# Four semaphores for the parts, the sums' read-back on ACT's queue, the bias in one block, and one strip copy in four on DVE

**Trace summary.** The page is one execution under the profiler, slowest core; times in us unless marked ns, Lnnn a source line. Parts: engine busy times, 40 slices in busy tenths (PEclk is TensorE's granted clock), DMA queues, the critical chain, the costliest instruction groups (busy, mean ns, idle before and its releaser), DMA issues.

```text
span 2220.9 us, 39147 instructions
## 1 busy us (share of the span) xinstructions
PE 1724.5 (78%) x15168; PEld 737.5 (33%) x15168; DVE 1358.6 (61%) x1652; ACT 1061.5 (48%) x758; POOL 1020.8 (46%) x905
## 2 busy tenths in 40 slices
PE   3497878868798686877868788686986869878885
PEld 2242333323333232333323333232332323323332
DVE  5374756747477574765747567564764747657564
ACT  1354455535455453554534555454554535545453
POOL 2154444445355443554534444443553435544563
PEclk8798988989899897998989899898997989979897
DMA  4768888788888888888788798887888888887894
GB/s 96 181 179 198 205 200 217 194 194 206 195 206 220 196 201 190 204 210 204 203 197 198 191 214 210 193 215 181 205 217 189 191 191 207 208 195 196 198 250 117
DMA packets 224281, 436.46 MB, mean 197 GB/s; under 512 B 89214, under 2 KB 136751, under 8 KB 219951
## 3 DMA queue, kind: packets, MB, share of 16 engines
q1 hardware_dynamic: 207968, 408.27, 77.3%
q10 hardware_dynamic: 16128, 25.70, 3.5%
HBM read 336.06 MB, written 84.93 MB: 190 GB/s over the span
## 4 chain that ended last, share of the span: by engine, by line
issue 32%; POOL 29%; SPq 13%; DMA 10%; PE 7%; DVE 5%; ACT 3%; POOLq 0%; ACTq 0%; DVEq 0%
POOL folded L383 29%; DMA parts_dram<-parts 7%; SPq L318 6%; PE ybank L581 3%; SPq L288 3%; DVE prod L817 2%; SPq L258 2%; SPq L272 1%; DMA sums_dram<-osb 1%; DMA relu<-blocks 1%; PE ybank L523 1%; PE ybank L613 1%; ACT patches L449 1%; ACT blocks L459 1%; PE obank L592 1%
## 5 line engine op out<-in xcount | busy, mean ns | idle before, releaser
L383 POOL TENSOR_TENSOR folded<-prod 128x448 f32<-128x448 f32 x896 | 1009.1, 1140 | 1178.7 <-DVE prod L817 1178.5
L817 DVE TENSOR_TENSOR prod<-ybank,relu 128x896 f32<-128x896 f32 x896 | 960.8, 1090 | 379.9 <-PE ybank L581 312.7
L449 ACT ACTIVATE patches<-patches 64x1792 f16<-64x1792 f16 x448 | 745.4, 1708 | 514.0 <-DMA patches<-parts_dram 380.2
L581 PE MATMUL ybank<-patches,wspan 128*64 128x448 f16 x7168 | 863.6, 376 | 155.1 <-DVE prod L817 114.8
L581 PEld LDWEIGHTS ybank<-patches,wspan 128*64 128x64 f16 x7168 | 368.2, 114 | 674.3 <-issue 265.1
L592 PE MATMUL obank<-patches,wbias 128*32 128x448 f16 x3584 | 237.6, 390 | 118.5 <-ACT osb L437 118.5
L599 PE MATMUL obank<-folded,esum 128*32 128x448 f32 x1792 | 228.4, 583 | 1.5 <-POOL folded L383 1.5
L523 PE MATMUL ybank<-sgn,convw 128*128 128x448 bf16 x1008 | 205.1, 357 | 8.0 <-DVE prod L817 4.5
L613 PE MATMUL ybank<-back,blocks 128*128 128x128 f32 (+1 forms) x448 | 70.6, 310 | 168.7 <-ACT blocks L459 168.7
L829 DVE TENSOR_TENSOR xs<-ybank,xs 128x1024 f32<-128x1024 f32 (+1 forms) x64 | 61.9, 967 | 204.7 <-PE ybank L613 204.6
L592 PEld LDWEIGHTS obank<-patches,wbias 128*32 128x32 f16 x3584 | 79.2, 101 | 256.1 <-ACT osb L437 136.4
(11 more groups left out here) (92 smaller groups left out, 423.4 us busy)
## 6 DMA issues: line engine op xcount, KB each, us to landing
patches<-parts_dram SPq DMA_DIRECT2D x1232, 224.0 KB, 6.4
parts_dram<-parts SPq DMA_DIRECT2D x128, 256.0 KB, 2.8
xs<-x_dram SPq DMA_DIRECT2D x128, 196.0 KB, 5.0
sums_dram<-osb ACTq DMA_DIRECT2D x112, 224.0 KB, 5.7
rows<-sums_dram SPq DMA_DIRECT2D x112, 224.0 KB, 3.2
out_dram<-xs SPq DMA_DIRECT2D x128, 196.0 KB, 3.6
relu<-blocks SPq DMA_DIRECT2D x256, 49.0 KB
patches<-gb_dram SPq DMA_DIRECT2D x1, 784.0 KB
```

The source lines that it names most:

```text
L383: pool.tensor_tensor(folded[:, u % 8, :], prod[:, u % 2, 0, :], prod[:, u % 2, 1, :], ALU.add).then_inc(fold_done, 1)
L449: act.activation(X2[0:COPIED_ROWS, e % 2, at], X1[0:COPIED_ROWS, e % 3, at], ACT.Copy).then_inc(copied, 1)
L581: mm = pe.matmul(bank("unit", p, n)[64 * t:64 * t + 64, h, 0:N], wspan[0:STACK_ROWS[stack], stack, g, h, :], of_group(e, stack, g), start= ...
L817: dve.tensor_tensor(prod[:, u % 2].rearrange("m h (n c) -> m h n c", c=GC), bank("unit", p, n)[:, :, 0:N].rearrange("m h (n c) -> m h n c" ...
```

**Starting point.**

| what | value |
|---|---|
| PE busy | 1724.5 us (78%) |
| DVE busy | 1358.6 us (61%) |
| ACT busy | 1061.5 us (48%) |
| GpSimd busy | 1020.8 us (46%) |
| product on DVE, line 817, 896 times | 1090 ns each |
| strip copy on ACT, line 449, 448 times | 1708 ns each |
| PE's bias matmuls (L592) idle for ACT's gather | 118.5 us |
| PE's output transposes (L613) idle for `arrange` | 168.7 us |
| DMA, all queues | 436.46 MB, mean 197 GB/s |

**Computes.**

```
gn(v): 32 groups of 2 channels; (v - mean) / sqrt(var + 1e-5)
x = x + conv3x3(sign(gn(x)), sign(w)) * scale[channel]
# involution on y = gn(x)
r   = relu(batchnorm(w_reduce @ y + b_reduce))        # 16 channels
ker = w_span @ r + b_span                             # 49 taps x 16 groups, one 7x7 kernel per pixel and group
x = x + sum over (ki, kj) of pad(y)[ki:, kj:] * ker[ki, kj]
```

**Change tried.** Each quarter of the parts has a semaphore of its own, so that a quarter's transfer waits for the same quarter of the pair before and no more for the quarter before it. `rows` is issued from ACT's queue at the last unit of the next strip. The bias matmuls of both stacks stand after unit 6 (before: after units 5 and 6). The fourth copy of a strip, at unit 5, is made by DVE.

```diff
-SUMS_B, BIAS, SUMS_A = 3, (5, 6), 7
-COPY_AT = {0: 0, 1: 1, 4: 2, 5: 3}
+SUMS_B, BIAS, SUMS_A, ROWS_AT = 3, 6, 7, 7
+COPY_AT, DVE_COPY_AT = {0: 0, 1: 1, 4: 2}, {5: 3}
...
-        d_written = sem("d_written")
+        d_written = [sem(f"d_written{k}") for k in range(4)]
+        copied_dve = sem("copied_dve")
...
                 sp.wait_ge(low_done, 4 * p + k + 1)
-                if 4 * p + k > 0:
-                    sp.wait_ge(d_written, DWRITE * (4 * p + k))
+                if p > 0:
+                    sp.wait_ge(d_written[k], DWRITE * p)
...
-                sp.wait_ge(d_written, DWRITE * 4 * (e // E + 1))
+                for k in range(4):
+                    sp.wait_ge(d_written[k], DWRITE * (e // E + 1))
...
-                    if e > 0:
-                        rows(e - 1)
...
                 if 4 * p + k >= 2:
-                    act.wait_ge(d_written, DWRITE * (4 * p + k - 1))
+                    before = 4 * p + k - 2
+                    act.wait_ge(d_written[before % 4], DWRITE * (before // 4 + 1))
...
+            def rows(e):
...
+                act.wait_ge(sums_written, 16 * (e + 1))
+                if group > 0:
+                    act.wait_ge(arranged, group)
+                if e > 0:
+                    act.wait_ge(rows_in, 16 * e)
...
+                act.dma_start(U[32 * eo:32 * eo + 32].rearrange("m g y n -> m g (y n)"), src).then_inc(rows_in, 16)
...
+                    if n % GP == ROWS_AT and e > 0:
+                        rows(e - 1)
...
-                    pe.wait_ge(copied, JX * (e + 1))
+                    pe.wait_ge(copied, (JX - 1) * (e + 1))
+                    pe.wait_ge(copied_dve, e + 1)
...
-                    if i in BIAS:
-                        bias(e, BIAS.index(i))
+                    if i == BIAS:
+                        bias(e, 0)
+                        bias(e, 1)
...
+            def copy_high(e, j):
+                dve.wait_ge(first_in[e % 3], FIRSTLOAD * (e // 3 + 1))
+                if e >= 2:
+                    dve.wait_ge(y_ready, GP * (e - 1))
+                at = slice(COPY * j, COPY * (j + 1))
+                dve.tensor_copy(X2[0:COPIED_ROWS, e % 2, at], X1[0:COPIED_ROWS, e % 3, at]).then_inc(copied_dve, 1)
...
                     product(p, n)
+                    if n % GP in DVE_COPY_AT and E * p + n // GP + 1 < EALL:
+                        copy_high(E * p + n // GP + 1, DVE_COPY_AT[n % GP])
```

More of the change, by code:

```diff
@@ L268, in parts_out @@
                 sp.wait_ge(low_done, 4 * p + k + 1)
-                if 4 * p + k > 0:
-                    sp.wait_ge(d_written, DWRITE * (4 * p + k))
+                if p > 0:
+                    sp.wait_ge(d_written[k], DWRITE * p)
                 for l in range(2):
                     sp.dma_start(D[p % 2, l].rearrange("m (y h n) -> m y h n", y=2, h=4)[:, :, k, :],
-                                 Ev[:, l, k % 2]).then_inc(d_written, 16)
+                                 Ev[:, l, k % 2]).then_inc(d_written[k], 16)
             def plane(e, l, a):
@@ L297, in second_stack @@
                                  plane(e, l, a)).then_inc(second_in[e % 2], 16)
[L299 to L305, removed]
-                if e > 0:
-                    sp.wait_ge(rows_in, 16 * e)
-                src = bass.AP(tensor=G.tensor, offset=(e % 2) * 128 * N, ap=[[JY * 8, 32], [8 * N, 16], [1, JY * 8]])
-                sp.dma_start(U[32 * eo:32 * eo + 32].rearrange("m g y n -> m g (y n)"), src).then_inc(rows_in, 16)
             def spread(p):
@@ L367, in _ @@
                         load(p + 2)
-            rows(EALL - 1)
             store(pairs - 1)
@@ L450, in copy_high @@
                                ACT.Copy).then_inc(copied, 1)
+            def rows(e):
+                p, eo = e // E, e % E % 4
+                group = 2 * p + (e % E) // 4
+                act.wait_ge(sums_written, 16 * (e + 1))
[3 more added lines that the diff above has]
+                    act.wait_ge(rows_in, 16 * e)
+                src = bass.AP(tensor=G.tensor, offset=(e % 2) * 128 * N, ap=[[JY * 8, 32], [8 * N, 16], [1, JY * 8]])
+                act.dma_start(U[32 * eo:32 * eo + 32].rearrange("m g y n -> m g (y n)"), src).then_inc(rows_in, 16)
             def arrange(group):
@@ L470, in _ @@
                 relu(0, k)
-            for j in range(JX):
+            for j in range(JX - 1):
                 copy_high(0, j)
@@ L495, in _ @@
             gather(EALL - 1)
+            rows(EALL - 1)
             arrange(2 * pairs - 1)
@@ L845, in _ @@
                 low(0, k)
+            copy_high(0, 3)
             for p in range(pairs):
```

**After the run.** New time over old: 0.9453, so faster.

The changed kernel takes 2100.96 us (median of 4 runs, 2096.88 to 2101.81), the kernel before 2221.97 us in the same comparison. The ratio is 0.9453, 95% interval 0.9425 to 0.9482: some 121 us less. The profiled execution took 2100.19 us; its span is 2098.4 us.

A forecast was written before the change was run, and what follows sets the result against it. The prediction took the spread to bound the kernel where the change acts. About 150 us saved by its earlier start and some 20 us from side gains led to 2050 us, range 1990 to 2115.

The forecast's parts named there:

- The spread starts 10.1 us earlier, and fifteen pairs of that are 150 us: Spread start at about 1119.8 instead of 1129.96, transposes near 1136.3 instead of 1146.3; about 150 us over fifteen pairs.
- some stop would remain: At the output transposes, ready near 1136.3: TensorE would arrive at 1134.9, earlier without gather waits, so it still stops.
- The change takes both waits out of SP: In SP's queue: 26.1 us a pair for sums and 11.5 for parts go, so the spread starts 10.1 us earlier.
- First stacks are issued earlier, copies wait less, the gather has more room: Side gains on stacks, ACT's copies and the gather; with a higher clock 1 to 2 us a pair, some 20 us.
- The granted clock: Over the pair, 0.91 before: should rise with fewer stops, counted within the 1 to 2 us a pair.
- the fuller transfer queues of a shorter pair: DMA share 0.85 becomes about 0.93 in a pair of 122 us, so transfers land later; no time given.
- a product delayed: On DVE, busy 84 of 132.9 us: a fourth copy can delay a product; no time given.
- A slower kernel, at about 2260 us: ACT waits for sums (26.1 us a pair), delaying copies and gathers: 150 us lost plus some 40; slower by over 0.5%: 0.03.

The follow-up runs named there:

- the two queue edits: The kernel before with only the four semaphores and the read-back on ACT's queue, bias and copies as before: 2097.41 us, ratio 0.9420.

**Why the prediction was right, and where its sum was off.**

**The main cause.** SP held the next pair's spread (the 16 transfers that carry the reduced channels R) back because each quarter of the parts (the normalized images, which SP writes to DRAM in four quarters) waited for the quarter before it to land in DRAM, for no need of the data. With a semaphore for each quarter the last four parts transfers go out in 2.54 us instead of 12.79 (one pair of each trace), and the spread starts as the second relu ends instead of 12 us later (mean of twelve pairs). Since `arrange` (ACT's preparation of a pair's output) overwrites the memory that the spread reads, and TensorE's output transposes wait for `arrange`, that time lay on the path. With these semaphores as the only edit the kernel took 2081.28 us against 2222; with all of the change but them it took 2208.53.

**The spread starts 10.1 us earlier, and fifteen pairs of that are 150 us.** Right in mechanism and size. From the end of the relu to the transposes the time fell by 11.7 us in the mean, and the two units around the transposes together lost 10.8 us. TensorE's idle time there fell only from 168.7 to 100.9 us in all, as TensorE now also arrives earlier: a stop at the bias just before, for the late gather (ACT's reading of the sums), is 1.17 us where it was 4.77 (one pair of each trace). That comes from the later bias and DVE's copy, and it only moves the stop: with the semaphores alone the idle time before the bias was still 112.4 us in all (118.5 before), that at the transposes 57.5 us, and the two units took 13.9 us together, against 13.4 with bias and copy added. The prediction said that some stop would remain, and one of about 6 us did.

**The change takes both waits out of SP, that for the sums and that for the parts, and so the spread starts earlier.** One half of this step failed. Of the two waits only that for the parts was on the path. The wait for the sums was the longer one in SP's queue, 447.9 us before, but with the read-back put back on SP that wait returned (458.9 us), the spread started 0.7 us late, and the kernel took 2061.95 us: 39 us faster than with the read-back on ACT. What stands behind that wait in most strips is the next second stack, which has to wait for TensorE to free its buffer anyway: without the wait for the sums, SP waits 460.3 us there, where it waited 66.8. A wait in a queue costs nothing as long as what stands behind it could not go, or is not needed, any sooner.

**First stacks are issued earlier, copies wait less, the gather has more room: some 20 us more.** The sign was wrong at the place that counts. A unit is one product on DVE, 56 to a pair; timed from product to product, the three units around the bias of the last strip grew by 2.05 us a pair, and unit 21, in the third strip, by 1.67. The granted clock over a pair rose only from 0.90 to 0.92 (mean of twelve pairs). The growth in the last strip came from the read-back on ACT's queue: those three units take 9.21 us with it there, and 5.77 with it on SP. ACT issues it as `arrange` ends, since it waits for `arrange`, and at that moment SP is in the middle of issuing the eight transfers of the first stack. The stack (the next strip's first patches from DRAM) then lands 11.7 us after the transposes begin, not 9.5 as with the read-back on SP; ACT's copies wait for it, the gather stands behind the copies, and TensorE's bias behind the gather. One such chain in the changed kernel's timeline (start us, us, engine, line, instruction, idle before):

```profile
1079.95 5.00 SPq L290 DMA_DIRECT2D patches<-parts_dram  x8
...
1081.71 0.33 ACTq L450 DMA_DIRECT2D rows<-sums_dram  x1
...
1094.17 3.28 ACT L437 ACTIVATE patches<-patches 64x1792 f16<-64x1792 f16 x2 [10.95 <-DMA patches<-parts_dram]
...
1097.36 0.61 ACT L425 ACTIVATE osb<-obank,alpha 128x448 f32<-128x448 f32 x1
...
1098.02 2.36 PE L596 MATMUL obank<-patches,wbias 128*32 128x448 f16 x32 [4.43 <-ACT osb L425]
```

And the same chain with the read-back in SP's queue, behind the stack:

```profile
1057.23 5.25 SPq L290 DMA_DIRECT2D patches<-parts_dram  x8
...
1062.59 0.52 SPq L311 DMA_DIRECT2D rows<-sums_dram  x1
...
1069.82 3.28 ACT L452 ACTIVATE patches<-patches 64x1792 f16<-64x1792 f16 x2 [9.31 <-DMA patches<-parts_dram]
...
1073.01 0.61 ACT L440 ACTIVATE osb<-obank,alpha 128x448 f32<-128x448 f32 x1
...
1073.68 1.70 PE L596 MATMUL obank<-patches,wbias 128*32 128x448 f16 x32 [2.87 <-ACT osb L440]
```

From the stack's first issue to the bias it is 18.1 us in the first and 16.4 in the second. The longer stop goes with a lower clock: two stretches of 10 us that begin about 15 us after the transposes show it, first in the changed kernel, then with the read-back on SP. The columns are the stretch, its length, the busy us of PE, PEld, DVE, ACT and POOL with counts, the granted clock, the DMA share and GB/s. The clock is 0.83, a mix of TensorE's levels of 1.2 and 2.4 GHz, against 1.00, 2.4 throughout. As a mean of twelve pairs it is 0.82 against 1.00, the stop at this bias 3.2 us against 1.3, and its 32 matmuls take 2.7 us against 1.7.

```profile
1096.80:1106.80 10.00, 8.78 (x88) 3.52 (x88) 3.91 (x4) 4.80 (x5) 2.88 (x3) 0.83 0.92 227
```

```profile
1074.10:1084.10 10.00, 8.90 (x100) 3.64 (x92) 7.13 (x8) 4.58 (x3) 5.07 (x5) 1.00 0.74 183
```

The collision is shown by moving the read-back alone: still on ACT's queue, but issued after the copies, the stack lands 9.6 us after the transposes begin, and the kernel took 2054.02 us, 47 us less than as changed. That edit also spares ACT its waits for the sums, which unit 11, where TensorE starts the next pair's convolution, shows to be worth about 0.4 us a pair, 6 us in all. Giving SP its old waits back, with the read-back left on ACT, took 2108.6 us, so that it is not SP running ahead. Nor is it the fuller transfer queues of a shorter pair, which the prediction had against the change: with one semaphore for all quarters again and the read-back on ACT a pair took 134.5 us, nearly as long as before (135.2), and the stack still landed 11.75 us after the transposes begin; in the kernel before it was 9.35, and with the semaphores alone, at 125.3 us a pair, 9.3. On why a second queue is no way around: the Trainium skill, DMA: Bandwidth & Descriptors, section "Issuing engines are not separate DMA queues", says that transfers of all issuing engines run on the same 16 DMA engines and interleave. The landing times of these runs agree: the transfers of a stack took 7.5 us in the median with a read-back issued into them from ACT, 5.7 with the read-back behind them.

**The later bias and DVE's copy.** The prediction put them partly on the side of gain (room for the gather) and partly of loss (a product delayed). Without them the semaphores and the read-back on ACT took 2097.41 us, 3.6 us less than with them, which is within the spread of the runs: together nothing, in the changed kernel. With the read-back on SP they are worth 19 us (2081.28 without, 2061.95 with them). Timed by unit they give at the bias of the last strip (10.95 to 9.21 us with the read-back on ACT, 7.74 to 5.77 with it on SP) and take at unit 21 (3.82 to 5.88 and 4.21 to 6.07), where a DVE copy stands before the next product and both bias blocks stand between the taps (the matmuls) of units 22 and 23. Of the two it is the bias that costs there, by the trace: DVE waits before product 22 for TensorE's next matmul of the statistics (line 517), which stands behind both bias blocks. First without the two edits, then in the changed kernel (start us, us, engine, line, instruction, idle before):

```profile
1024.20 0.94 PE L594 MATMUL obank<-patches,wbias 128*32 128x448 f16 x16
...
1027.26 0.16 DVE L793 TENSOR_SCALAR small<-mbank 128x1 f32<-128x1 f32 x1 [2.33 <-PE mbank L516]
```

```profile
1024.69 2.92 PE L596 MATMUL obank<-patches,wbias 128*32 128x448 f16 x32
1024.93 0.61 DVE L833 COPY patches<-patches 64x1792 f16<-64x1792 f16 x1
...
1029.73 0.16 DVE L796 TENSOR_SCALAR small<-mbank 128x1 f32<-128x1 f32 x1 [4.19 <-PE mbank L517]
```

In the mean of twelve pairs that wait is 4.0 us against 2.5, and the copy's 0.61 us lies ahead of it in time that DVE would have idled. So the forecast cost of the copy, a delayed product, does not show at this place. No run has one of the two edits without the other. Gain and loss are of one size, and why the balance differs with the queue of the read-back stays open.

**Copies before the gather.** That ACT sits in copies while the gather stands behind them is true and not enough: with the copies behind the gather TensorE waited 2.4 us for it in place of 81.3, and the kernel took 2096.03 us, no less. Unit 11 grew by 4 us a pair, as the read-back on ACT now held up the next pair's sign. One wait was traded for another on the same in-order engine.

**A slower kernel, at about 2260 us, if ACT's new waits for the sums hold back copies and gathers.** ACT's new waits for the sums are there (49.8 us before the sign, 46.4 before copies), but the kernel took 2101 us. On TensorE they show at unit 11 alone, with about 0.4 us a pair; what the move cost beyond that came through the transfers, not through ACT's waiting.

Each step is the difference of two kernels that were timed, so that they add up by construction: 141 us from the semaphores alone; 19 more from bias and copy while the read-back stays on SP; 39 lost by moving the read-back to ACT's queue at that unit. 2222 - 141 - 19 + 39 is 2101. The intervals of the ratios are some 6 to 9 us either way. Against the prediction's sum: its 150 us for the spread measured 141, and its 20 us for the rest came out as a loss of 20. The forecast of 2050 us was 51 too low for the second of these above all, and the range held the time because it was wide, not because the side terms were right.

**What to carry to other kernels.**

Ask of every wait in an issuing queue what stands behind it and when that is needed: here the shorter wait cost 141 us and the longer one nothing. One semaphore that counted the whole stream made each quarter's transfer wait for the one before it; give each buffer that is reused its own. Before moving a small transfer to another queue, look at which large transfer is under way at that moment and who waits for it; on ACT's queue the place in time mattered by 47 us (2100.96 to 2054.02), and at the later place that queue showed no cost against SP's (2061.95).

**What the hardware showed that I had not expected.**

Where a fold on GpSimd and one of DVE's new copies overlap in time, the one that started second took longer. The 111 folds that began inside a copy took 1435 to 1527 ns, longer than the usual 1135 ns by the rest of the copy less 0.13 to 0.15 us. The 51 copies that began inside a fold took 667 to 783 ns, longer than the usual 608 ns by the rest of the fold less 0.12 to 0.13 us, and the fold took its usual time (1127 to 1140 ns). In the three kernels with all copies on ACT (the one before, the semaphores alone, the two queue edits) 9, 3 and 0 of the 896 folds took over 1281 ns; in the changed kernel 134 did, of which 23 began in no copy and stay unexplained. The Trainium skill, Trainium Architecture — The Big Picture, section "What this means for kernel authors", says that DVE and GpSimd share a port pair, under an exclusive lock; the folds and copies agree with that. DVE's products waited 38.7 us in all for folds, 39.7 in the kernel before, so that the longer folds cost nothing that these runs show.
